# Maxima of the masked cross attention go into a 25th row of the placed queries by small transfers

**Profile.** One profiled execution on the slowest core, in us unless ns is written; L12 is line 12 of the kernel. 1 busy time (PEld: TensorE's weight loads), 2 busy tenths in 40 slices (PEclk: granted clock), 3 DMA queues, 4 the chain that ended last, 5 costly groups with the idle time before them and its releaser, 6 DMA issues.

```text
span 1063.7 us, 15495 instructions
## 1 busy us (share of the span) xinstructions
PE 852.7 (80%) x5662; PEld 486.6 (46%) x5670; DVE 600.1 (56%) x1615; ACT 400.8 (38%) x687; POOL 239.8 (23%) x241
## 2 busy tenths in 40 slices
PE   4678885988886787469499779975888888887997
PEld 2334453654433343357367434432333434343797
DVE  5555664534545543534463364548687787775463
ACT  2333433432242323111132243331566566655433
POOL 3100041326042122225331211021000100004255
PEclk8799997998987968789789898986899999997999
DMA  9910001222043000131300243122224114211653
GB/s 276 306 55 1 2 30 50 73 82 77 20 136 90 10 27 24 39 85 38 104 2 0 61 128 103 30 73 77 90 61 120 50 42 120 60 32 56 199 196 118
DMA packets 64006, 83.65 MB, mean 79 GB/s; under 512 B 9010, under 2 KB 40658, under 8 KB 63244
## 3 DMA queue, kind: packets, MB, share of 16 engines
q1 hardware_dynamic: 58620, 73.37, 22.7%
q0 software_dynamic: 5312, 9.29, 2.8%
HBM read 50.42 MB, written 35.29 MB: 81 GB/s over the span
## 4 chain that ended last, share of the span: by engine, by line
PE 54%; DVE 21%; issue 9%; DMA 5%; POOL 5%; ACT 4%; SPq 2%; POOLq 0%; DVEq 0%; ACTq 0%
PE PS L183 47%; DVE KB L2024 6%; DVE KB L1626 2%; PE PS L689 2%; POOL RB L2349 1%; DVE Ht L1540 1%; SPq L2458 1%; DVE st L1527 1%; DVE ON L1693 1%; POOL d L2339 1%; DMA QB<-KB 1%; POOL dbuf L2269 1%; POOL ve L2218 1%; DVE OT L1668 1%; DVE CX L1668 1%
## 5 line engine op out<-in xcount | busy, mean ns | idle before, releaser
L2024 DVE TENSOR_REDUCE KB<-PS 128x2 fp32r<-128x1024 f32 x128 | 154.3, 1220 | 37.5 <-PE PS L183 36.2
L1301 ACT ACTIVATE PT<-PS 77x512 f32<-77x512 f32 x192 | 98.2, 591 | 159.3 <-PE PS L183 136.6
L2218 POOL TENSOR_TENSOR ve<-ve,nh 128x4 f32<-128x4 f32 x40 | 41.3, 1033 | 369.1 <-DVE ve L1535 368.9
L183 PE MATMUL PS<-CX 32*128 32x154 f32 (+3 forms) x768 | 105.9, 548 | 18.0 <-DVE OT L1668 6.8
L1626 DVE TENSOR_REDUCE KB<-PS 128x16 fp32r<-128x1232 f32 x48 | 69.1, 1440 | 73.8 <-PE PS L183 73.7
L1459 ACT ACTIVATE PT<-PS 128x1024 f32<-128x1024 f32 x74 | 75.7, 1024 | 50.1 <-PE PS L183 49.0
L183 PE MATMUL PS<-QB,KB 64*128 64x512 f32 x256 | 61.9, 480 | 29.2 <-DVE KB L2024 19.0
L183 PEld LDWEIGHTS PS<-CX 32*128 32x128 f32 (+1 forms) x768 | 47.6, 214 | 56.5 <-DVE OT L1668 15.8
L183 PE MATMUL PS<-KB,QB 64*128 64x512 f32 x256 | 66.9, 524 | 6.9 <-DVE KB L2024 4.8
L183 PE MATMUL PS<-PT,VB 128*32 128x512 f32 x384 | 56.2, 661 | 9.2 <-DVE KB L1626 7.1
L183 PE MATMUL PS<-PT,RB 128*32 128x256 f32 x592 | 60.0, 413 | 1.4 <-ACT PT L1459 1.4
(11 more groups left out here) (340 smaller groups left out, 1560.1 us busy)
## 6 DMA issues: line engine op xcount, KB each, us to landing
S<-RA SPq DMA_DIRECT2D x20, 256.0 KB, 2.4
zq<-STG SPq DMA_DIRECT2D x18, 256.0 KB, 3.0
QB<-zq SPq DMA_DIRECT2D x16, 256.0 KB, 2.7
KB<-zk SPq DMA_DIRECT2D x64, 64.0 KB, 2.5
RA<-in_l_w SPq DMA_DIRECT2D x16, 256.0 KB, 3.0
RR<-zq SPq DMA_DIRECT2D x16, 192.0 KB
dbuf<-in_c_fill SPq DMA_DIRECT2D x1, 2580.0 KB, 21.0
RB<-d SPq DMA_DIRECT2D x10, 256.0 KB, 3.1
```

What stands on the lines that cost most here:

```text
L183: return e.matmul(o, l, r, start=first, stop=last, skip_group_check=True)
L1301: e.activation(slot[s][0:NK, :], PS[0:NK, 4 + j, :], ACT.Exp, bias=0.0, scale=a.scale).then_inc(*expd(i, r, j))
L2024: e.tensor_reduce(o, PS[:, k:k + 2, :], AX, ALU.max).then_inc(*rmax("s", s, t, p2))
L2218: e.tensor_tensor(ve[:, 8 * par + 4:8 * par + 8], ve[:, 8 * par:8 * par + 4], nh[:, :], ALU.pow).then_inc(*rstd(*key))
```

**Timings so far.**

| what | value |
|---|---|
| kernel before, median of 3 | 1066.3 us |
| the profiled execution, its own time | 1065.66 us |
| its span | 1063.7 us |
| TensorE busy | 852.7 us (80%) |
| VectorE busy | 600.1 us (56%) |
| chain that ended last, TensorE | 54% of the span |
| chain that ended last, VectorE | 21% |
| chain that ended last, DMA | 5% |
| span from 646 to 672 us: TensorE, VectorE busy | 23.55, 12.82 of 26 us |
| span from 672 to 696 us: TensorE, VectorE busy | 20.45, 15.43 of 24 us |
| granted clock, 622 to 646 us | 0.86 |
| granted clock, 646 to 672 us | 1.00 |

**Computes.**

```python
neg = -jnp.finfo(attn.dtype).max
attn = jnp.einsum('bhnd,bhmd->bhnm', q, k) * scale
attn = jnp.where(mask[:, None, :, :], neg, attn)
attn = softmax1(attn)            # softmax with one more logit of 0
out = jnp.einsum('bhnm,bhmd->bhnd', attn, v)
```

**Modification.** In the masked attention the selector product is left out. Instead four transfers of one unit (`subtrahends`) copy four rows of `MTc` each into row 24 of a row group of `QP1`, once the maxima are cast and the placed queries have landed; the key product then takes 25 rows, the last of which is -1 times the maximum. TensorE waits for these transfers where it waited for the placed queries. In the program order the front's last two positions of units 20 to 23 and the back's positions of units 21 to 23 shift.

```diff
                     if a.mask:
                         w.wait_ge(*kr1.at("k", a.n0, 3))
                         w.wait_ge(*ld["l1"].all())
-                        w.wait_ge(*qr1[i % 2].at(i, 3))
+                        w.wait_ge(*mq[i % 2].at("x", i, 3))
...
-                            mm(e, PS[0:M, 4 + j, :], KP1[32 * j:32 * j + 24, CK * r + NKP * b:CK * r + NKP * b + M],
-                               QP1[i % 2][32 * j:32 * j + 24, 512 * r:512 * r + 512], True, False)
-                    for j in range(4):
-                        m = mm(e, PS[0:M, 4 + j, :], SEL[32 * j:32 * j + 32, r, 0:M], MTc[i % 2][32 * j:32 * j + 32, :], False, not a.mask)
-                        if not a.mask:
+                            mm(e, PS[0:M, 4 + j, :], KP1[32 * j:32 * j + 25, CK * r + NKP * b:CK * r + NKP * b + M],
+                               QP1[i % 2][32 * j:32 * j + 25, 512 * r:512 * r + 512], True, False)
+                    if not a.mask:
+                        for j in range(4):
+                            m = mm(e, PS[0:M, 4 + j, :], SEL[32 * j:32 * j + 32, r, 0:M], MTc[i % 2][32 * j:32 * j + 32, :], False, True)
                             m.then_inc(*scored(i, r, j))
...
                 elif kind == "l3x":
                     queries(i)
                     yield
+                    yield from idle(3)
+                    subtrahends(i)
+                    yield
...
+            def subtrahends(i):
+                w.wait_ge(*mtc.at(i))
+                w.wait_ge(*qr1[i % 2].at(i, 3))
+                for j in range(4):
+                    e.dma_start(QP1[i % 2][32 * j + 24:32 * j + 25, :].rearrange("o (r c) -> o r c", r=4).bitcast(F32),
+                                MTc[i % 2][32 * j:32 * j + 4, :].bitcast(F32)).then_inc(*mq[i % 2]("x", i, j))
...
-                    streams.append((front(i), [0.03, 0.25, 0.5, 0.75, 0.95] if cross(i) else FRONT[units[i][0]]))
+                    streams.append((front(i), ([0.03, 0.25, 0.5, 0.73, 0.88] if i >= 20 else [0.03, 0.25, 0.5, 0.75, 0.95]) if cross(i) else FRONT[units[i][0]]))
...
-                    streams.append((back(i - 1), [0.06, 0.31, 0.38, 0.56, 0.63, 0.81, 0.84]))
+                    streams.append((back(i - 1), [0.12, 0.33, 0.4, 0.57, 0.64, 0.82, 0.86] if i > 20 else [0.06, 0.31, 0.38, 0.56, 0.63, 0.81, 0.84]))
...
-            weave((back(23), [0.06, 0.31, 0.38, 0.56, 0.63, 0.81, 0.88]), (tail(22), [0.05 * n for n in range(9)]), (self_norms(0), 20))
+            weave((back(23), [0.12, 0.31, 0.38, 0.56, 0.63, 0.81, 0.88]), (tail(22), [0.05 * n for n in range(9)]), (self_norms(0), 20))
```

**Estimate beforehand.** Between 600 and 713 us TensorE was taken to set the pace, shared each step with VectorE's reduction of the raw scores. Gain 3.1 us less transfer cost 1.1 us gave net 2.0 us: 1064.3 us, range 1060.5 to 1068.5.

**Outcome.** New time over old: 1.0075, so slower.

The changed kernel takes 1073.95 us (median of 20 runs, 1067.98 to 1080.42), the kernel before 1066.33 us beside it (20 runs, 1060.48 to 1075.63). The ratio is 1.0075 with a 95% interval of 1.0052 to 1.0098: slower by about 8.0 us (5.5 to 10.5) by the ratio, 7.6 us by the medians. The profiled execution took 1074.66 us, its span 1072.7 us.

What follows compares the result with a forecast made beforehand.

Steps and rivals of the forecast that it cites:

- The transfer chain's length: Before a unit's first key product: cast ends 661.99, four issues about 1.6 us, last landing some 2.5 us after starting, near 665.7.
- How much of the chain was hidden: Values product about 0.6 us late in two units, units 20 and 23 hiding the transfers by reordering; cost about 1.1 us.
- The gain: Masked attention, 16 selector groups of 0.33 us removed: 5.3 us if all counted, together about 3.1 us expected.
- The nine rounds tied to VectorE's reduction: Of twelve rounds beside a reduction, nine tied to its bank or waiting for VectorE anyway: about 0.05 us each, 0.5 in all.
- The two rounds followed by a projection: Two of the twelve rounds beside a reduction, followed by other work: gain 0.33 us each.
- The round at the low clock: One of the twelve rounds beside a reduction lies at the low clock: gain 0.6 us.
- The last unit's four rounds: Four rounds with no reduction beside them: gain 0.33 us each, 1.3 us.
- The clock: Idle time ahead of key products lowers TensorE's clock for one or two more stretches: 1069 us; chance of slower 0.18.

Runs made afterwards that it cites:

- second pair of traces: The changed kernel and the kernel before, each run once more unchanged for a second trace and more times: changed kernel 1072.28 us, ratio to before 1.0043.

**Why the prediction was wrong.**

The forecast was 1064.3 us in a range of 1060.5 to 1068.5; measured were 1073.95 us, slower by 0.75% (0.52 to 0.98). The main cause of the measured outcome is the new wait for the transfers of the maxima in front of each unit's first key product. TensorE stands idle there for 2.54, 2.41, 1.07 and 0.23 us, 6.25 us in the four units, and lost more to the clock behind the first one: the stretch from unit 20's transposes of the maxima to the self attention took 115.72 and 114.50 us in two traces of the changed kernel and 111.21 us in the changed kernel without transfers and without their wait, so the wait cost 3.3 to 4.5 us there. With the same transfers waited for one round later, and the selector product kept in that first round, the kernel took 1060.88 us (ratio to before 0.9974, interval 0.9946 to 1.0001) against the change's 1.0075. With the wait and the transfers added and all selector products kept it took 1070.46 us (1.0054, interval 1.0034 to 1.0074), and that stretch was 4.1 us longer than before (117.88 against 113.76). So the wait makes it slower, with the removal or without it.

**The transfer chain's length** was forecast well. I had 3.7 us from the end of the cast to the product (1.6 us of issue and a landing near 2.5 us after the last issue starts) and the traces show 3.9 to 4.0. Its parts were off: issuing the four took 2.6 us, and the product started about 2.0 us after the last issue began (2.60 - 0.65 + 614.18 = 616.1 to 618.15). "Anatomy of one DMA — SWDGE (gpsimd) path" in the Trainium skill's "DMA: Bandwidth & Descriptors" gives about 2.0 us as the fixed cost of one transfer from GpSimd; the trace of these, which SyncE issues, shows nearly the same.

**How much of the chain was hidden** is the step that failed. The prediction said that the wait would cost about 0.6 us in two units, and that unit 20 would hide it since its transposes moved ahead of a projection. It read one unit's slack, 664.80 - 661.99 = 2.81 us between cast and key product in unit 22, and carried it over to the others. The trace of before had the other units too: the cast ended at 610.59 in unit 20 and 631.66 in unit 21, the key products started at 611.98 and 633.05, so both had 1.39 us of slack:

```profile
609.90 0.69 DVE L1639 CAST KB<-PS 128x512 fp32r<-128x512 f32 x1 [2.79 <-PE PS L624]
611.98 0.51 PE L183 MATMUL PS<-RR 24*128 24x512 f32 x4
630.98 0.68 DVE L1639 CAST KB<-PS 128x512 fp32r<-128x512 f32 x1
633.05 0.51 PE L183 MATMUL PS<-RR 24*128 24x512 f32 x4
```

A chain of 3.9 us less the slacks of units 20, 21 and 22 gives 2.5, 2.5 and 1.1 us, which is what was measured (2.54, 2.41, 1.07). Nothing had moved in unit 20: the shifted positions change TensorE's order at one place only, a group of four transposes in unit 23's back, and the projection stands ahead of the transposes of the maxima in both kernels (610.49 and 612.36 after, 606.93 and 608.80 before). I had taken the new positions for a new order without laying the two streams side by side. For unit 22 itself, the one unit that was read, the forecast of 0.6 us was near the 0.75 us lost. In unit 23, where no cost was forecast, the wait is 0.23 us: four transposes stand ahead of the key product as foreseen, and hid most of it. All in all the transfers were put at 1.1 us and cost 3.3 to 4.5 us.

**The gain** was forecast at 3.1 us. Between the transposes, 1.8 us of that was forecast and 0.4 us came. The nine rounds tied to VectorE's reduction, put at 0.05 us each and 0.5 in all, were right in size: beside unit 23's raw scores, at full clock, it is 4.98 and 6.21 us from one round's raw scores to the next and 5.68 from the last to the transposes after, and 5.01, 6.26 and 5.72 us before. Without selector and transfers 0.23 of the 0.4 us came in a single round of unit 20 (4.84 us to the next raw scores against 5.07). The two rounds followed by a projection, for which I had put 0.33 us each, gave nothing: the projection too waits for a bank that the reduction frees. Without selector and transfers these rounds took 5.01 and 6.74 us, before 5.02 and 6.73. The round at the low clock, put at 0.6 us, gave nothing either (7.88 us from raw scores to raw scores without selector, 7.90 before): the values product at its end took 1.90 us in place of 1.50, as the low clock lasted further into it.

The last unit's four rounds, put at 1.3 us, gave 3.7 us in the changed kernel, but not by the mechanism of the forecast. At full clock the last two rounds gave 0.23 us together (19.48 us from the `Ht` transposes to the self attention in every kernel without selector there, within 0.01, and 19.71 in both with it). The first round gave nothing: from unit 23's transposes of the maxima to those of `ON` it is 8.84 us without selector and 8.85 with it, and 9.21 in the order of before, so that the four transposes moved ahead of the key product gave 0.36 us. The rest is the clock in the second round: from its output projection (`S,OC`) to the `Ht` transposes it took 6.59 us before, nearly all at the low level, and 3.49 at full clock in the changed kernel. With two transfers in place of four the low clock fell there as well, and it took 6.39 us without the selector group: 0.2 us for the group itself. The removal without the wait, reordering and clock included, made the whole stretch 2.6 us shorter (111.21 against 113.76), near the forecast 3.1, but by luck: 2.2 of it came in the last unit, 1.55 in the round whose low clock was shorter in that run (5.04 against 6.59 us).

**The clock** was the rival of the prediction, put at 1069 us, and part of what happened. Behind unit 20's 2.54 us wait the granted clock was 0.54 over 7 us, where the kernel before had 1.00, and unit 20's 2.54 us of wait became 4.7 us by unit 21's transposes (26.14 against 21.43 us). In unit 21 it went the other way: that unit already had a wait of 1.5 us for VectorE in the same round and a granted clock of 0.66 from 636 to 646 us, and the new wait of 2.41 us came in its place, so that only 0.2 us was lost from there to unit 22's transposes (30.63 against 30.43 us), and in the second pair of traces 1.1 us was won (29.43 against 30.50). Unit 22 lost 0.75 us. Together 5.7 us in the first traces, 4.4 us in the second pair.

**What stays open** is the rest of the 8 us. Of the 5.7 and 4.4 us lost up to unit 23's transposes the changed kernel wins 3.7 us back by the self attention, in both of its traces. Over both parts 2.0 us is left in the first pair of traces and 0.6 us in the second: (82.20 + 33.52) - (76.54 + 37.22) = 1.96 us, (80.97 + 33.53) - (76.60 + 37.26) = 0.64 us. The measured times differ by more, 8.0 us (5.5 to 10.5) in twenty runs and 4.6 us (1.2 to 8.0) in a later comparison, both by the ratio. With the wait added and all products kept the two agree better: 4.1 us in the stretch, 5.8 us (3.6 to 7.9) in the times. What is left lies in stages whose order the change leaves alone, and which spread by 3 to 5 us from trace to trace; whether the wait shifts them on average, through the clock or otherwise, two traces of each kernel can't tell. That the wait is the cause rests on the kernel that waits one round later and the kernel with the wait added, on their times and their traces; how much of the 8 us stands in other stages, and why, is not shown.

**What to carry to other kernels.**

When a product is replaced by a transfer, take the chain from the last write to the first read (here cast, four serial issues, landing: 3.9 us) and subtract from it the slack of every place where it is used, one by one; the slacks here were 1.39, 1.39, 2.81 and 3.13 us, and the smallest two made the result. Where the slack is too short, leave the first use on the old path and let the transfers serve the later ones. And ask first whether the removed work was alone in setting the pace: twelve groups of 0.33 us, 4.0 us of TensorE's order, left their rounds 0.4 us shorter in all, because a reduction on another engine ended at the same moment.

**What the hardware showed that was not expected.**

- A transfer of 8 KB from four partitions into a row of one partition took 0.65 us of SyncE's queue, a 192 KB one with 24 partitions as its destination 0.39 to 0.52 us. The small one was not the cheaper to issue.
- Similar waits had different prices: 2.54 us of idle TensorE cost 4.7 us in unit 20, where the granted clock behind it was 0.54 over 7 us against 1.00 before, and 2.41 us cost 0.2 us in unit 21 (in the second traces it won 1.1 us), where the low clock had been there before. With two transfers in place of four, and waits of 1.32 and 1.17 us, the same two stretches together cost 0.4 us (2.5 lost, 2.1 won); in the second the low clock lasted less long (0.62 over 3 us and 0.89 over 5) than in the kernel that had no such wait at all (0.66 over 10).
